# Delta attention: placing, level masks, decay sums and output norm moved between engines and slots

**Profiler page.** How to read it: one execution, slowest core, us unless ns; L and a number is a source line. 1 busy time by engine, 2 the same in 40 slices (tenths; PEclk the granted TensorE clock), 3 DMA queues, 4 the chain that set the end, 5 groups by cost and what they waited for, 6 DMA issues and landing times. The chain is left out here.

```text
span 8043.8 us, 271416 instructions
## 1 busy us (share of the span) xinstructions
PE 6799.7 (85%) x118712; PEld 4816.6 (60%) x118712; DVE 5751.5 (72%) x10171; ACT 3577.8 (44%) x6436; POOL 2800.7 (35%) x1921
## 2 busy tenths in 40 slices
PE   7999789999998898898998998998997798445566
PEld 3444478888886566666665665665664555345434
DVE  6666379999997786786885885885886577842366
ACT  3555245555554565564664664664664222210121
POOL 0110023332332673673773773773772000011000
PEclk8999599999999999999999999999998899555557
DMA  0000000000000321221221221221220000000000
GB/s 15 1 1 1 2 6 5 4 4 4 4 3 10 78 73 48 69 75 44 73 74 43 73 75 42 76 75 42 76 76 17 16 1 2 2 3 4 5 0 14
DMA packets 187953, 249.14 MB, mean 31 GB/s; under 512 B 58998, under 2 KB 85493, under 8 KB 185845
## 3 DMA queue, kind: packets, MB, share of 16 engines
q1 hardware_dynamic: 186740, 231.40, 11.0%
HBM read 27.84 MB, written 2.10 MB: 4 GB/s over the span
## 5 line engine op out<-in xcount | busy, mean ns | idle before, releaser
L1702 POOL TENSOR_TENSOR XNT<-XNT 128x1024 f32<-128x1024 f32 x384 | 907.0, 2362 | 317.9 <-DVE XNT L1871 312.8
L1773 PE MATMUL wa_front<-w_wqkv,wa_xT 128*128 128x512 f32 x1920 | 941.4, 614 | 30.0 <-ACT wa_qT L1766 11.1
L1705 POOL TENSOR_TENSOR XNT<-XNT,wa_rnorm 128x1024 f32<-128x1024 f32 x320 | 608.7, 1902 | 256.6 <-ACT wa_rnorm L1728 232.2
L1773 PEld LDWEIGHTS wa_front<-w_wqkv,wa_xT 128*128 128x128 f32 x1920 | 334.7, 194 | 296.6 <-issue 256.7
L1868 DVE TENSOR_TENSOR XNT<-wa_front,w_scaled 128x1024 f32<-128x1024 f32 x320 | 390.3, 1220 | 159.4 <-PE wa_front L1773 159.4
L447 PE MATMUL a0h_ring<-a0h_QT,a0h_KT 32*128 32x512 f32 (+3 forms) x1536 | 443.8, 549 | 14.4 <-ACT a0h_E L565 10.4
L565 ACT ACTIVATE a0h_E<-a0h_ring 128x512 f32<-128x512 f32 (+1 forms) x640 | 320.5, 555 | 279.9 <-PE a0h_ring L447 278.6
L1871 DVE TENSOR_TENSOR XNT<-wa_front,w_scaled 128x512 f32<-128x512 f32 x640 | 409.2, 681 | 0.0
L1878 DVE TENSOR_REDUCE wa_least<-wa_sq 128x16 f32<-128x1024 f32 x320 | 380.0, 1187 | 14.6 <-ACT wa_sq L1720 12.6
L1720 ACT ACTIVATE wa_sq<-wa_front 128x1024 f32<-128x1024 f32 x320 | 326.0, 1020 | 133.4 <-PE wa_front L1773 105.2
L1779 PEld LDWEIGHTS wa_front<-consts,XNT 128*128 128x128 f32 x2560 | 277.9, 142 | 158.4 <-POOL XNT L1705 109.5
(11 more groups left out here) (621 smaller groups left out, 17523.9 us busy)
## 6 DMA issues: line engine op xcount, KB each, us to landing
wa_v_look<-wa_v_all SPq DMA_DIRECT2D x960, 128.0 KB, 2.4
wa_v_look<-wa_v_all SPq DMA_DIRECT2D x640, 64.0 KB, 2.1
wal_v_look<-wal_v_all SPq DMA_DIRECT2D x192, 128.0 KB, 2.4
wal_v_look<-wal_v_all SPq DMA_DIRECT2D x128, 64.0 KB, 2.1
w_wqkv<-in_L_ffn_Wqkv_dram SPq DMA_DIRECT2D x6, 1024.0 KB, 6.4
w_wo<-in_L_ffn_Wo_dram SPq DMA_DIRECT2D x6, 512.0 KB, 6.9
w_wqkv<-in_L_ffn_Wqkv_dram SPq DMA_DIRECT2D x12, 256.0 KB, 7.7
f2w_raw<-in_L_ffn_w_dram SPq DMA_DIRECT2D x48, 64.0 KB, 1.9
```

The costliest lines, as they stand in the source:

```text
L1702: g.tensor_tensor(rot[:, at], rot[:, at], part[:, at], ALU.add).then_inc(s[summed], 1)
L1705: g.tensor_tensor(rot[:, at], rot[:, at], spread(rnorm[:, at, :], HDW), ALU.mult).then_inc(s[done], 1)
L1773: last = pe.matmul(front[:, first + i, :], x_of(which), wqkv[:, (2 * n + i) * 512:(2 * n + i + 1) * 512], start=True, stop=True)
```

**Old kernel.**

| | before |
|---|---|
| time, median of 3 executions | 8070.39 us |
| lowest to highest | 8049.4 to 8073.55 us |
| time of the profiled execution | 8045.66 us |
| its span | 8043.8 us |
| 200 us of the delta attention (2000 to 2200 us): TensorE busy | 190.71 us |
| VectorE busy | 181.54 us |
| ScalarE busy | 101.57 us |
| GpSimd busy | 61.03 us |
| multiply by 1/std on VectorE (L1472), 64 times, first start to last | 1085.8 to 2577.8 us |

**Computes.**

```python
mixed = causal_conv(x @ qkv_w.T)              # 4 taps for each channel
q, k, v = split(mixed)                        # 8 heads of 128
z = x @ z_w.T
beta = sigmoid(x @ b_w.T)
g = -exp(A_log) * softplus(x @ a_w.T + dt_bias)
for t in tokens:                              # S: 128 x 128 for each head and sequence
    S = S * exp(g[t])
    S = S + outer(k[t], (v[t] - k[t] @ S) * beta[t])
    o[t] = q[t] @ S
o = o / sqrt(mean(o * o) + eps) * norm_w
out = (o * silu(z)) @ out_w.T
x = x + out
```

**Patch.**

- The placing of `XTc` on the diagonal of `XT` goes from four copies on VectorE to one GpSimd multiply of the repeated `XTc` with a mask of the four diagonal blocks, which writes zeros elsewhere.
- The masks of the five levels are one GpSimd instruction in place of two, and the first addition to the identity waits for it. GpSimd computes `sb` ahead of it.
- VectorE computes the gate product `ga` later, behind `o`, in place of ahead of the first addition (`XTc` from `lev`), and it is now g times the mask `upto`. The decay sums are one product with `after` stationary and 512 columns of `ga` moving, in place of four products of 128 columns with `ga` stationary.
- 1/std is no longer multiplied into `y`: the output projection runs on the unscaled `y`, and the factor is applied per block when the output is added to `X`, in four instructions in place of one.

```diff
--- before.py
+++ after.py
@@ -959,10 +959,10 @@
     o, osq, y, yT, newS = (st.sb(n, four) for n in ("o", "osq", "y", "yT", "newS"))
     bank = [st.ps(f"bank{n}", (P, G, P)) for n in range(8)]
     s = st.sems("xs_ready raw_ps raw_copied conv_ready hist_kept ga_ready dt_ps E_ready sb_ready "
-                "strict_ready incl_ready gram_ps N_ready Nc_ready lev0_ready lev_ready zt_ps zt_ready t_ps T_ready "
+                "strict_ready incl_ready gram_ps N_ready Nc_ready lev_ready zt_ps zt_ready t_ps T_ready "
                 "T64a_ready T64b_ready x_ps X_ready x4_ready x5_ready x6_ready ktok_ps ktok_ready vtok_ps vtok_ready z_ps tanh_ready "
                 "gatez_ready qk_ps AT_ready kS_ps qS_ps qS_used R_ready u_ps u_ready uend_ready o_ps o_done s_ps "
-                "loaded scaled w_ps w_ready newS_ready s_used msq_ready std_ready y_ready yT_ps yT_ready out_ps added chain")
+                "loaded scaled w_ps w_ready newS_ready s_used msq_ready std_ready rstd_ready y_ready yT_ps yT_ready out_ps added chain")
     K, T0 = 0, TAPS - 1
     QC = 1
     LZ, LX, LD = 6, 6, 5
@@ -1177,7 +1177,7 @@
                     pe.wait_ge(s["ga_ready"], j + 1)
                     if j >= 1:
                         pe.wait_ge(s["E_ready"], j)
-                    four_of(bank[7], lambda b: ga[:, b, :], lambda b: c.upto, s["dt_ps"])
+                    pe.matmul(flat(bank[7][:]), c.after, flat(ga[:]), start=True, stop=True).then_inc(s["dt_ps"], 1)
                 zt(3)
                 vtok_part(0)
                 tx(3)
@@ -1321,20 +1321,24 @@
                     if r >= 1:
                         g.wait_ge(s["s_used"], r)
                     g.tensor_tensor(newS[:], S[:], spread(of_chunk(decays[:, 2], r), P), ALU.mult).then_inc(s["newS_ready"], 1)
+                if j is not None:
+                    if j >= 1:
+                        g.wait_ge(s["strict_ready"], j)
+                    g.tensor_tensor(sb[:], c.strict.unsqueeze(1).broadcast_to(four),
+                                    spread(of_chunk(nb_all[:], j), P), ALU.mult).then_inc(s["sb_ready"], 1)
                 if q is not None:
                     g.wait_ge(s["Nc_ready"], q + 1)
                     if q >= 1:
                         g.wait_ge(s["zt_ps"], LZ * q)
                         g.wait_ge(s["X_ready"], LD * q)
-                    g.tensor_tensor(lev[:, 0], Nc[:], small[:, 0:1, :].broadcast_to(tiny), ALU.mult).then_inc(s["lev0_ready"], 1)
-                    g.tensor_tensor(lev[:, 1:SMALL], Nc[:].unsqueeze(1).broadcast_to([P, SMALL - 1, G, 32]),
-                                    small[:, 1:SMALL, :].unsqueeze(2).broadcast_to([P, SMALL - 1, G, 32]),
+                    g.tensor_tensor(lev[:], Nc[:].unsqueeze(1).broadcast_to([P, SMALL, G, 32]),
+                                    small[:, 0:SMALL, :].unsqueeze(2).broadcast_to([P, SMALL, G, 32]),
                                     ALU.mult).then_inc(s["lev_ready"], 1)
-                if j is not None:
-                    if j >= 1:
-                        g.wait_ge(s["strict_ready"], j)
-                    g.tensor_tensor(sb[:], c.strict.unsqueeze(1).broadcast_to(four),
-                                    spread(of_chunk(nb_all[:], j), P), ALU.mult).then_inc(s["sb_ready"], 1)
+                    g.wait_ge(s["X_ready"], LD * (q + 1))
+                    g.tensor_tensor(XT[:, q % 2].rearrange("p b (k x) -> p b k x", x=32),
+                                    XTc[:].unsqueeze(2).broadcast_to([P, G, 4, 32]),
+                                    c.head_blocks.rearrange("p (k x) -> p k x", x=32).unsqueeze(1).broadcast_to([P, G, 4, 32]),
+                                    ALU.mult).then_inc(s["x4_ready"], 1)
                 if j is not None:
                     g.wait_ge(s["E_ready"], j + 1)
                     g.wait_ge(s["sb_ready"], j + 1)
@@ -1387,11 +1391,6 @@
                     v.wait_ge(s["X_ready"], LD * q + n + 1)
                     v.transpose(flat(T[:]), flat(XTc[:])).then_inc(s["T_ready"], 1)
 
-                def place():
-                    for k in range(4):
-                        last = v.tensor_copy(XT[quarter(k), slot, :, quarter(k)], XTc[quarter(k)])
-                    last.then_inc(s["x4_ready"], 1)
-
                 if q is not None:
                     v.wait_ge(s["gram_ps"], q + 1)
                     v.wait_ge(s["strict_ready"], q + 1)
@@ -1401,14 +1400,10 @@
                     chain(v.tensor_tensor(kS[:], bank[5][:], decay[0], ALU.mult))
                     v.wait_ge(s["vtok_ready"], r + 1)
                     v.tensor_tensor(R[:], vtok[:, r % 2], kS[:], ALU.subtract).then_inc(s["R_ready"], 1)
-                if j is not None:
-                    if j >= 1:
-                        v.wait_ge(s["dt_ps"], j)
-                    v.tensor_tensor(ga[:], c.after.unsqueeze(1).broadcast_to(four),
-                                    spread(of_chunk(g_all[:], j), P),
-                                    ALU.mult).then_inc(s["ga_ready"], 1)
                 if q is not None:
-                    v.wait_ge(s["lev0_ready"], q + 1)
+                    v.wait_ge(s["lev_ready"], q + 1)
+                    if q >= 1:
+                        v.wait_ge(s["x4_ready"], q)
                     v.tensor_tensor(XTc[:], lev[:, 0], ident, ALU.add).then_inc(s["X_ready"], 1)
                     v.wait_ge(s["X_ready"], LD * q + 1)
                     if q >= 1:
@@ -1417,8 +1412,12 @@
                     v.transpose(flat(T[:]), flat(XTc[:])).then_inc(s["T_ready"], 1)
                 if e is not None:
                     v.wait_ge(s["out_ps"], e + 1)
+                    v.wait_ge(s["rstd_ready"], e + 1)
                     mine = X[:].rearrange("p (b t) d -> p b t d", b=G)[:, :, e % BLOCKS, :]
-                    v.tensor_tensor(mine, bank[4][:], mine, ALU.add).then_inc(s["added"], 1)
+                    for b in range(G):
+                        last = v.scalar_tensor_tensor(out=mine[:, b], in0=bank[4][:, b, :], scalar=rstd[:, b:b + 1],
+                                                      in1=mine[:, b], op0=ALU.mult, op1=ALU.add)
+                    last.then_inc(s["added"], 1)
                 if r is not None:
                     v.wait_ge(s["u_ps"], r + 1)
                     v.tensor_tensor(u[:], bank[7][:], beta, ALU.mult).then_inc(s["u_ready"], 1)
@@ -1428,6 +1427,12 @@
                     if r >= 1:
                         v.wait_ge(s["msq_ready"], r)
                     v.tensor_tensor(o[:], bank[6][:], decay[0], ALU.mult).then_inc(s["qS_used"], 1)
+                if j is not None:
+                    if j >= 1:
+                        v.wait_ge(s["dt_ps"], j)
+                    v.tensor_tensor(ga[:], c.upto.unsqueeze(1).broadcast_to(four),
+                                    spread(of_chunk(g_all[:], j), P),
+                                    ALU.mult).then_inc(s["ga_ready"], 1)
                 grow(1)
                 convolve(0, 0, 1)
                 if r is not None:
@@ -1445,12 +1450,10 @@
                 convolve(0, 1, T0)
                 if r is not None:
                     v.wait_ge(s["o_done"], r + 1)
-                    v.tensor_tensor(y[:], o[:], gatez[:, r % 2], ALU.mult)
+                    v.tensor_tensor(y[:], o[:], gatez[:, r % 2], ALU.mult).then_inc(s["y_ready"], 1)
                 grow(3)
                 convolve(1, 0, 2)
                 grow(4)
-                if q is not None:
-                    place()
                 convolve(1, 2, T0)
                 if q is not None:
                     v.wait_ge(s["x_ps"], LX * q + 5)
@@ -1468,8 +1471,7 @@
                     v.tensor_copy(XT[0:64, slot, :, 64:P], bank[4][0:64, :, 0:64]).then_inc(s["x6_ready"], 1)
                 if r is not None:
                     v.wait_ge(s["std_ready"], r + 1)
-                    chain(v.reciprocal(rstd[:], std[:]))
-                    v.tensor_tensor(y[:], y[:], spread(rstd[:], P), ALU.mult).then_inc(s["y_ready"], 1)
+                    v.reciprocal(rstd[:], std[:]).then_inc(s["rstd_ready"], 1)
             v.wait_ge(s["added"], CHUNKS)
     st.end_step()
```

**Effect.** The edit hardly moved the run time (-0.18%).

| | before | after |
|---|---|---|
| median of 20 executions | 8068.74 us | 8053.36 us |
| lowest to highest | 8042.36 to 8079.24 us | 8035.86 to 8065.98 us |
| ratio to before | | 0.9982, 95% interval 0.9974 to 0.9990 |
| span of the profiled execution | 8043.8 us | 8038.2 us |
| VectorE busy, 1030 to 2600 us | 1398.41 us | 1219.72 us |

The kernel is faster by 0.18%, 14.5 us (8 to 21). VectorE lost 179 us of work in the stretch, and little of that became time.

The account below looks back on a forecast made before the run. Both engines bound the 23.7 us step: TensorE busy 95%, VectorE holding the stretch to the third round. -0.55 + 0.69 = about +0.1 us a step, +6 us over 64 steps: 8074 us, 8 in 10 between 8042 and 8100.

Parts of the forecast that it names:

- the four placing copies of VectorE: Behind the inverse's small products on VectorE: removing four copies of 0.48 us, in a part with slack, worth next to nothing.
- TensorE sets the pace from the third round to the gram product, VectorE that of the stretch before: VectorE holds the step up to the transpose releasing the third round; then TensorE runs its own list to the gram product.
- u earlier by 0.55 us: On VectorE ahead of the third round: u starts about 0.55 us earlier, the addition to X no longer in its way.
- `ga` 0.69 us later: On VectorE between u and the third round, without a gap: ga adds 0.69 us, where before it filled a wait.
- the addition to X in four pieces: On VectorE before u: goes from 0.65 us to about 4 x 0.25 us, which mostly fits before u.
- the single product of the decay sums: On TensorE: the 512-column product ends in front of the third round, which VectorE releases, so it gives little.
- the way to the faster side: TensorE alone sets the pace: 64 x 0.48 = 31 us less, 8040 us; chance of faster by over 0.3%: 0.26.
- the multiply by 1/std: On VectorE at y: removing it takes away 1.54 us, with the 0.38 us that the transpose of y waited.
- the same kind of stall at the first addition: On VectorE: 1.35 us beside GpSimd's mask instruction against 0.285 us for that size; about 1.1 us goes.

**Why the prediction was wrong.**

The forecast was 8074 us, 0.1 us a step slower than before, with no measurable change the likeliest. The measured ratio was 0.9982, 8053.36 against 8068.74 us: faster, by a small but clear amount.

**The main cause of the measured outcome.** The gain is what the placing of the 32 x 32 blocks gave. The fifth join of the inverse, the first of the two larger products behind the placing (L1088 and L1092 of the kernel before), waited for VectorE's four copies, 0.28 us in each step of the kernel before (15.6 us over 55 steps), and does not wait for GpSimd's single multiply. With the placing alone moved to GpSimd the kernel before got faster by 0.30% (0.9970, 0.9959 to 0.9981), its step 0.23 us shorter. With the placing alone put back, the kernel after stood at 0.9995 (0.9984 to 1.0005), no longer different from before, and TensorE began the join 0.24 us later again. The other parts nearly cancel. TensorE's wait for y, which ended, gave about 0.40 us a step in the mean. The stretch from the projection of q (L1162) to the first product of the value projection (L1110) grew by 0.49 us, through `ga` in its new place and the four additions to X. Put in alone, 1/std at the addition to X gave 0.9981, as much as the whole change; in the kernel after, the late `ga` takes that back.

**The step that failed: the four placing copies of VectorE were said to lie in a part with slack and to be worth next to nothing.** They were worth 0.24 us a step, 15 us. The stretch was judged by VectorE's slack as a whole, and TensorE was said to run there through its own list. VectorE has time to spare there, but its copies carried a release, and TensorE stood still until it came. The groups by line of the kernel before had it, in TensorE's row of the join: 15.6 us idle, released by the copy. That the load of VectorE was not the point is shown by a kernel that does the same four copies and only puts the two that the join reads first: the join came forward by the same 0.25 us.

The price of the copies was misread too. The forecast took 4 x 0.48 us as their work. In the kernel before:

```profile
1821.78 1.95 DVE L1392 COPY a_XT<-a1s_XTc 32x128 f32<-32x128 f32 x4
...
1821.91 1.27 POOL L1343 TENSOR_TENSOR a1s_Estrict<-a1s_E,a1s_sb 128x512 f32<-128x512 f32 x1 [11.19 <-ACT a1s_E L1286]
...
1823.87 0.31 PE L1088 MATMUL a1s_bank<-a1s_Zt,a_XT 32*32 32x32 f32 x5 [0.28 <-DVE a_XT L1392]
```

Taken one by one, three of the four copies take about 0.2 us, and the second, begun 0.06 us behind GpSimd's `Estrict`, takes 1.29; so it is in 61 of 64 steps. Four undisturbed copies would have ended about 1 us earlier, ahead of ScalarE's eviction that the join waits for as well. That is an estimate from these numbers; no run here takes the clash away and leaves the order.

**Not right as a whole: TensorE sets the pace from the third round to the gram product, VectorE that of the stretch before.** It holds from the first value product to the fifth round, 5.50 us in every kernel, but not for the fifth join behind it. It holds for the stretch before: from the start of u on VectorE to the first value product it is 6.01 us, to 0.01, in the kernel before and in four others, 6.11 us in the kernel with the order of the copies changed, and 6.59 us in the two kernels with `ga` behind `o`.

**Right, in both of its terms: u earlier by 0.55 us, `ga` 0.69 us later, together about +0.1.** The sixth join and u in the kernel before, and then in the kernel after:

```profile
1826.62 0.67 PE L1098 MATMUL a1s_bank<-a_XT,a1s_Zt 64*64 64x64 f32 x8 [0.49 <-ACT a1s_Zt L1242]
...
1834.47 0.68 DVE L1424 TENSOR_TENSOR a1s_u<-a1s_bank,a_beta_all 128x512 f32<-128x512 f32 x1
```

```profile
1820.81 0.68 PE L1098 MATMUL a1s_bank<-a_XT,a1s_Zt 64*64 64x64 f32 x8 [0.49 <-ACT a1s_Zt L1242]
```

Against the sixth join u starts at 7.85 us before and at 7.26 after (u at 1828.07 us), 0.59 us earlier. In the two of eight steps in which TensorE also turns the weights of the next head it is only 0.2 us earlier, in the mean 0.48. From u on, `ga` puts 0.57 us in: it takes 0.68 us, but the next instruction of VectorE starts 0.60 us behind its start. The sum is +0.09 us a step; the kernel after with the placing back on VectorE had a step 0.10 us longer than the kernel before. The two terms as forecast make +0.14, which it rounded to 0.1. Both were somewhat too large, and the errors partly cancel, which is luck. The forecast time is also a little off its own sum: 6 us more than 8070.39 are 8076 us, not 8074. What `ga`'s new place costs against its old one is less than 0.57: with `ga` moved back to the front the stretch from the projection of q to the first value product fell by 0.32 us (0.9967 in place of 0.9982, with intervals that overlap), since there it collides with GpSimd's masks, takes 2.03 us and makes u 0.28 us later.

**Right for this kernel: the addition to X in four pieces mostly fits before u.** The four took 1.12 us against 0.65, and u began 0.19 us behind the end of TensorE's product, where it can begin 0.04 us behind it. With this part alone put into the kernel before it was not so: u began 0.46 us behind its product (0.38 in the kernel before), and the stretch from the projection of q to the first value product grew by 0.18 us, though the wait for y had gone.

**Right: the single product of the decay sums gives nothing.** Alone it measured 0.9999 (0.9987 to 1.0011), and no part of the step moved by more than 0.02 us. So the way to the faster side that the forecast named, with TensorE alone setting the pace, `ga` in small gaps and 0.1 us from this product, is not what made the kernel faster.

**Half seen: the multiply by 1/std.** Its 1.54 us was read as work. It was 0.7 us of work and a stall beside GpSimd's `newS`, which had begun 0.06 us ahead of it. With two of the placing copies put first, the multiply began ahead of `newS` and took 0.73 us, and TensorE no longer waited for y. The forecast saw the same kind of stall at the first addition (1.35 us against 0.285) and not here. The Trainium skill, in "SBUF — State Buffer", section "Who interferes with whom", says that a VectorE instruction with two SBUF inputs contends with a GpSimd instruction that reads SBUF, and that the order of issue decides who blocks. The traces agree in both directions: 1.54 and 1.05 us in the one order, 0.73 and 1.49 in the other.

**What stays open.** The steps of the profiled runs explain 8 of the 14.5 us that the 20 executions give, with an interval from 8 to 21. The kernel before with the placing on GpSimd also ran some 9 us under what its steps say (24 against 15), which its interval just holds. Outside the stretch from the loop's first sixth join to its last, the profiled executions of the eight kernels, which differ only within the loop, take from 6538 to 6568 us, so a rest of this size can be chance; no run here settles it. The single GpSimd instruction for the masks, with `sb` ahead of it, was never run by itself.

**What to carry to other kernels.**

An instruction on an engine with slack can still be on the path: look for the row of the engine that sets the pace whose idle time names it, and ask what its semaphore releases. The cheapest repair may be the order of the instructions and the place of the increment. Here, with the two of four copies that are needed first also done first, the kernel before got faster by 0.59%, three times the gain of the whole change; about a third of that was the earlier release, the rest came from a tie between VectorE and GpSimd that happened to fall the other way. When a VectorE instruction takes about double the time of its like, look at what GpSimd began just before it: a tie that falls the other way can be worth as much as taking the instruction out.

**What the runs showed of the hardware.**

- A tie of 0.06 us between VectorE and GpSimd cost 0.5 us in six of eight steps: about 1.5 us for the multiply by 1/std begun 0.06 to 0.13 us behind `newS` (61 of 64 steps), 0.7 to 0.8 us begun ahead of it in the kernel with two placing copies first.
- The same shows for three other pairs, each with both instructions reading SBUF. VectorE's convolution step took 1.63 us, not 0.75, when it began 0.19 us behind the placing; GpSimd's `Estrict`, next in line and begun while that step ran, took 1.72 in place of 1.27; `ga`, put back ahead of the first addition, took 2.03 in place of 0.68 when it began 0.17 us behind GpSimd's masks. The timeline of the kernel after shows the first two:

```profile
1839.71 1.27 POOL L1338 TENSOR_TENSOR a_XT<-a1s_XTc,consts 128x512 f32<-128x512 f32 x1 [13.39 <-DVE a1s_XTc L1390]
1839.90 1.63 DVE L1378 SCALAR_TENSOR_TENSOR a1s_conv<-a_hist,a_taps,a1s_conv 128x512 f32<-128x512 f32 x1
...
1840.94 1.72 POOL L1347 TENSOR_TENSOR a1s_Estrict<-a1s_E,a1s_sb 128x512 f32<-128x512 f32 x1
```

- An instruction of VectorE with one of its two inputs in PSUM ran beside GpSimd at full speed: in the kernel after `N` took 0.69 us from 1822.61 us on, as it does in the kernel before (0.68 us), while GpSimd's `newS` ran from 1822.00 to 1823.06 us:

```profile
1822.00 1.06 POOL L1323 TENSOR_TENSOR a1s_newS<-a_S,a_decays 128x512 f32<-128x512 f32 x1
```

- The placing copies, with one SBUF input each, were stalled too. Four took 1.95 us beside `Estrict` in the kernel before, 1.29 of them the second. With the order changed, the first two took 1.43 us while `Estrict` ran and the other two 0.45 us after it.
